# Up projections as seven products in place of eight: a residual MoE kernel on one core

## The chip, the core and the metric

The kernel runs on one core of a Trainium2 chip. The metric is device time in microseconds of one execution, as the median of three runs. TensorE multiplies into PSUM; ScalarE and VectorE read PSUM and SBUF; GpSimd works in SBUF; the SyncE queue (SP) issues the transfers.

## The reference

The input x is 2 sequences of 1024 tokens with D = 256. Layer 0 is a mixture of dense pairs (D to F = 1024 and back), layer 1 a GELU pair whose second matrix has 64 of its 256 rows chosen by sequence.

```python
def _dense(x, wi, wo):
    return jax.nn.relu(x @ wi) @ wo
s0, s1, s2 = (_dense(x, share_wi[i], share_wo[i]) for i in range(3))
out_a = _dense(x, expert_wi[type_idx], expert_wo[type_idx])          # per sequence
out_b = _dense(x, expert_wi[type_idx + 1], expert_wo[type_idx + 1])  # per sequence
expert_out = out_a * wa + out_b * wb           # softmax weights of the pair
gi = concatenate([expert_out[:, 0], s0[:, 0], s1[:, 0], s2[:, 0]])   # first token
g = softmax(relu(gi @ gate_w1) @ gate_w2)      # four weights per sequence
x = x + expert_out * g0 + s0 * g1 + s1 * g2 + s2 * g3
h = gelu(x @ fc1_w.T + fc1_b)
x = x + concatenate([h @ fc2_w.T + fc2_b, h @ experts_w[indices].T + experts_b[indices]])
```

## The kernel before

Everything is kept transposed: D or F on the 128 partitions, tokens on the columns, in four tiles of 512 tokens. D is two halves (DK = 2), F eight chunks (NF = 8). Every operand is split into a rounded high part (`*_hi`) and the remainder (`*_lo`); one product of 128x128 weights with 128x512 tokens is three matmuls: hi x hi, hi x lo and lo x hi (`product`, L369).

The work is 24 units in a fixed order: 12 of the shared pairs (three pairs, four tiles; the last two pairs in a hardware loop), 4 of the first expert, 4 of the second, 4 of layer 1. A unit walks the eight chunks. For chunk f it waits for the hidden chunk (`hid_ready`), issues the up projection of chunk f + 2 (`up`, L375: two products into one of two `hid_ps` banks) and then the down projection of chunk f (`down`, L382: two products, one for each half of D, accumulated over the chunks in `out_ps`). ScalarE makes the high part of a chunk as a relu out of PSUM (`relu`, L505), VectorE the low part (`relu_lo`, L620); in layer 1 ScalarE writes a GELU (`gelu_chunk`, L512) and VectorE splits it (`gelu_split`, L626). So there are always two chunks between an up projection and its use.

The order within each engine's queue is written by hand as a list over (unit, chunk). In the last unit of a weight set, ScalarE and VectorE split the next set chunk by chunk (`split`, L542 and L665), as the old chunks come free; SP loads the set after it into the other half of `stage`. VectorE evacuates the finished units (`take_out`, L676) and keeps all shared outputs in SBUF (`share_out`). The gate's small matmuls stand in two units of the second expert. The mixture (`mixture`, L770) is spread one or two operations a chunk over five units (`MIX_RATE`, L204). At the end the results are transposed on TensorE (`turn_y`, L400) and stored. GpSimd only makes constants. The first product waits for its operands one by one:

```python
pe.wait_ge(x_hi_done, k + 1)
if k == 0:
    pe.wait_ge(w_hi_done, 1)
pe.matmul(ps, hi_w, x_hi[:, 0, k, :], start=(k == 0), stop=False)
pe.wait_ge(x_ready, k + 1)
pe.matmul(ps, hi_w, x_lo[:, 0, k, :], start=False, stop=False)
```

## Time and profile before

| | |
|---|---|
| median of three runs | 543.09 us (542.32 to 543.65) |
| span of the profiled execution | 540.9 us |
| instructions | 6323 |
| TensorE matmuls busy | 535.1 us (99%), 2376 matmuls |
| VectorE busy | 275.6 us (51%) |
| ScalarE busy | 180.5 us (33%) |
| GpSimd busy | 0.9 us |

The span runs from the first to the last instruction of the profiled execution, whose own time is not listed apart from it; the runs' times also hold what lies around the span. A busy time is the share in which at least one instruction of the engine runs; matmuls overlap, so TensorE's is no measure of how fast it issues.

### The profile page before, as it was taken

Reading aid. Unit: us, or ns where it says so; the run is one execution under the profiler, and the core shown is the slowest. Engines: PE = TensorE matmul, PEld = TensorE weight load, DVE = VectorE, ACT = ScalarE, POOL = GpSimd, SP = SyncE. Lnnn points to the kernel's source line nnn. Section 1 sums busy time; section 2 is a strip of 40 time slices with the busy share of each in tenths; the row PEclk is TensorE's granted clock in tenths of the full one; section 3 lists DMA queues with packets and bytes.
Section 4 is the critical chain, followed back from the end, with each engine's and each line's share of the span. In section 5 each row is a group of like instructions: output and inputs, shape, how many; then the busy total and the mean of one; then the engine's idle time right before and its main releaser. Section 6 shows DMA issues by size and latency. Waiting matters only on the chain.

```text
span 540.9 us, 6323 instructions
## 1 busy us (share of the span) xinstructions
PE 535.1 (99%) x2376; PEld 442.1 (82%) x2376; DVE 275.6 (51%) x461; ACT 180.5 (33%) x310; POOL 0.9 (0%) x8
## 2 busy tenths in 40 slices
PE   8999999999999999999999999999999999999997
PEld 6888888888888888888888888888888888888885
DVE  3642545432325523334543552563569879978443
ACT  4422224322224422223422432432344464333331
POOL 0000000000000000000000000000000000000000
PEclk9999999999999999999999999999999999999999
DMA  8955000400000050000040031016000000000211
GB/s 218 210 117 157 1 2 0 134 23 1 0 0 1 2 154 0 0 0 0 0 156 0 1 101 55 0 29 127 2 0 2 0 0 21 1 1 15 64 38 40
DMA packets 52829, 22.64 MB, mean 42 GB/s; under 512 B 24388, under 2 KB 52804, under 8 KB 52804
## 3 DMA queue, kind: packets, MB, share of 16 engines
q1 hardware_dynamic: 52804, 22.31, 15.7%
q8 instruction: 16, 0.26, 0.2%
q14 instruction: 9, 0.07, 0.1%
HBM read 20.20 MB, written 2.10 MB: 41 GB/s over the span
## 4 chain that ended last, share of the span: by engine, by line
PE 97%; DMA 1%; SPq 1%; DVE 0%; ACT 0%; issue 0%
PE hid_ps L371 16%; PE out_ps L371 16%; PE out_ps L372 16%; PE out_ps L373 16%; PE hid_ps L372 16%; PE hid_ps L373 16%; DMA stage<-in_L_cond_share_wo_dram 1%; PE turn_ps L411 1%; SPq L271 0%; DVE share_out L700 0%; DVE w_lo L638 0%; PE out_ps L429 0%; PE out_ps L419 0%; PE hid_ps L411 0%; ACT w_hi L525 0%; DVE hid_lo L623 0%
## 5 line engine op out<-in xcount | busy, mean ns | idle before, releaser
L623 DVE SCALAR_TENSOR_TENSOR hid_lo<-hid_ps,hid_hi 128x512 fp32r<-128x512 f32 x160 | 110.6, 691 | 193.1 <-ACT hid_hi L510 192.8
L510 ACT ACTIVATE hid_hi<-hid_ps 128x512 fp32r<-128x512 f32 x160 | 95.6, 598 | 229.0 <-PE hid_ps L373 228.8
L371 PE MATMUL hid_ps<-x_hi,w_hi 128*128 128x512 f32 x382 | 149.9, 392 | 0.1
L371 PE MATMUL out_ps<-hid_hi,w_hi 128*128 128x512 f32 x384 | 149.4, 389 | 0.0
L373 PE MATMUL out_ps<-hid_hi,w_lo 128*128 128x512 f32 x384 | 149.4, 389 | 0.0
L372 PE MATMUL out_ps<-hid_lo,w_hi 128*128 128x512 f32 x384 | 149.4, 389 | 0.0
L373 PE MATMUL hid_ps<-x_hi,w_lo 128*128 128x512 f32 x382 | 148.7, 389 | 0.0
L372 PE MATMUL hid_ps<-x_lo,w_hi 128*128 128x512 f32 x382 | 148.6, 389 | 0.0
L371 PEld LDWEIGHTS hid_ps<-x_hi,w_hi 128*128 128x128 f32 x382 | 71.7, 188 | 15.5 <-DVE hid_lo L623 0.5
L373 PEld LDWEIGHTS out_ps<-hid_hi,w_lo 128*128 128x128 f32 x384 | 72.1, 188 | 15.0
L371 PEld LDWEIGHTS out_ps<-hid_hi,w_hi 128*128 128x128 f32 x384 | 72.1, 188 | 15.0
L372 PEld LDWEIGHTS out_ps<-hid_lo,w_hi 128*128 128x128 f32 x384 | 72.1, 188 | 14.9
L373 PEld LDWEIGHTS hid_ps<-x_hi,w_lo 128*128 128x128 f32 x382 | 71.7, 188 | 15.0
L372 PEld LDWEIGHTS hid_ps<-x_lo,w_hi 128*128 128x128 f32 x382 | 71.8, 188 | 14.4
L673 DVE TENSOR_TENSOR w_lo<-stage,w_hi 128x512 fp32r<-128x512 f32 (+2 forms) x72 | 40.9, 578 | 32.9 <-ACT w_hi L553 32.4
L553 ACT CAST w_hi<-stage 128x512 fp32r<-128x512 f32 (+3 forms) x72 | 37.6, 532 | 47.6 <-PE out_ps L373 47.6
L519 ACT ACTIVATE gelu<-hid_ps,b 128x512 f32<-128x512 f32 x32 | 22.1, 690 | 41.0 <-PE hid_ps L373 41.0
L631 DVE CAST hid_hi<-gelu 128x512 fp32r<-128x512 f32 x32 | 13.6, 424 | 20.9 <-ACT gelu L519 20.9
L633 DVE TENSOR_TENSOR hid_lo<-gelu,hid_hi 128x512 fp32r<-128x512 f32 x32 | 22.2, 692 | 1.1
L692 DVE COPY share_out<-out_ps 128x512 f32 (+1 forms) x24 | 15.5, 686 | 1.3 <-PE out_ps L373 0.2
L789 DVE SCALAR_TENSOR_TENSOR share_out<-share_out,gate 128x512 f32<-128x512 f32 x16 | 11.8, 739 | 0.1
L540 ACT COPY stage<-gelu 128x512 f32<-128x512 f32 x8 | 5.0, 623 | 11.2 <-DVE gelu L663 11.2
(63 smaller groups left out, 124.5 us busy)
## 6 DMA issues: line engine op xcount, KB each, us to landing
stage<-in_L_cond_expert_wi_dram SPq DMA_DIRECT2D x8, 512.0 KB, 4.6
stage<-in_L_cond_expert_wo_dram SPq DMA_DIRECT2D x4, 1024.0 KB, 8.1
stage<-in_L_cond_share_wi_dram SPq DMA_DIRECT2D x4, 512.0 KB, 5.0
stage<-in_L_cond_share_wo_dram SPq DMA_DIRECT2D x2, 1024.0 KB, 8.3
out_dram<-mix SPq DMA_DIRECT2D x8, 256.0 KB, 2.3
...
```

Of the source, the lines that this page charges most:

```text
L371: pe.matmul(ps, hi_w, hi_m, start=start, stop=False)
L372: pe.matmul(ps, hi_w, lo_m, start=False, stop=False)
L373: return pe.matmul(ps, lo_w, hi_m, start=False, stop=stop)
L510: act.activation(hid_hi[:, g % RING, :], hid_ps[g % 2][:, :], ACT.Relu).then_inc(hi_done, 1)
L519: act.activation(gelu[:, g % 2, :], hid_ps[g % 2][:, :], ACT.Gelu, bias=b1[:, g % NF:g % NF + 1])\
L553: op = act.copy(dst, src)
L623: dve.scalar_tensor_tensor(out=hid_lo[:, g % RING, :], in0=hid_ps[g % 2][:, :], scalar=0.0, in1=hid_hi[:, g % RING, :].bitcast(f32), op0=A ...
L631: dve.tensor_copy(hid_hi[:, g % RING, :], gelu[:, g % 2, :]).then_inc(gelu_hi, 1)
L633: dve.tensor_tensor(hid_lo[:, g % RING, :], gelu[:, g % 2, :], hid_hi[:, g % RING, :].bitcast(f32), ALU.subtract).then_inc(hid_ready, 1)
L673: op = dve.tensor_tensor(dst, src, hi.bitcast(f32), ALU.subtract)
L692: op = dve.tensor_copy(dst, ps)
L789: op = dve.scalar_tensor_tensor(out=x1, in0=a, scalar=g[:, w:w + 1], in1=c, op0=ALU.mult, op1=ALU.add)
```

## The change

Two chunks of F, the two halves of D and the two token tiles of one sequence make a 2 x 2 by 2 x 2 block product. The new kernel computes it by Strassen's scheme in Winograd's form: seven products P1 to P7 in place of eight, four sums of weight blocks (S1 to S4), four of x blocks (T1 to T4) and sums of the products. The four output blocks are 11 = P1 + P2, U2 = P1 + P6, U3 = U2 + P7, 22 = U3 + P5, 21 = U3 + P4, 12 = U2 + P5 + P3. Three PSUM banks hold them: P2 is accumulated onto P1 in the first (so block 11 is complete after the second product, and P1 alone is copied to SBUF by ScalarE before that), P6 and then P7 + P4 are in the second, P5 + P3 in the third. VectorE makes U2, U3, 22, 21 and 12 into SBUF, each from one bank and one SBUF tile.

A step is one pair of chunks and one sequence; there are 12 passes of four steps, 48 in all. In loop `it` TensorE alternates the seven up products of step it + 1 with the eight down products of step it. ScalarE makes the high parts (`high`), VectorE the low parts (`low`). GpSimd makes the weight sums and the low parts of the weights, and for the second sequence and for layer 1 the x sums and most of their low parts. The shared outputs are no longer kept in SBUF: they are written to a DRAM tensor (`held`) and read back for the mixture, whose third part ScalarE and GpSimd prepare. The passes of one sequence's experts and the mixture of each sequence stand at fixed loops (`MIX`, `MIX_EARLY`, `MIX_LATE`, `X_SUMS`, `X_SPLIT`), and the weights of layer 1 are loaded by small transfers and transposed by VectorE in loops 35 to 39. `UP_SPLIT` has 30 loops in which the up weights of a coming set are split. The rest of the kernel is rewritten around this; the core of the diff:

```diff
--- before.py
+++ after.py
@@ residual_moe_program @@
-            def up(tile, f):
-                for k in range(DK):
...
-                    mm = product(hid_ps[f % 2][:, :], w_hi[:, f, cols], w_lo[:, f, cols],
-                                 x_hi[:, tile, k, :], x_lo[:, tile, k, :], k == 0, k == DK - 1)
...
+    PASSES = [(0, 0, "share", 0), (0, 1, "share", 0), (1, 0, "share", 1), (1, 1, "share", 1),
+              (2, 0, "first", None), (3, 0, "second", None), (4, 0, "share", 2), (4, 1, "share", 2),
+              (5, 1, "first", None), (6, 1, "second", None), (7, 0, "last", None), (7, 1, "last", None)]
...
+    W_A11, W_A22, W_A12, W_S1, W_S2, W_S3, W_S4 = range(7)
+    X_B11, X_B21, X_B22, X_T1, X_T2, X_T3, X_T4 = range(7)
+    PRODUCTS = {"P1": (W_A11, X_B11, 0, True, False), "P2": (W_A12, X_B21, 0, False, True),
+                "P6": (W_S2, X_T2, 1, True, True), "P7": (W_S3, X_T3, 1, True, False),
+                "P4": (W_A22, X_T4, 1, False, True), "P5": (W_S1, X_T1, 2, True, False),
+                "P3": (W_S4, X_B22, 2, False, True)}
+    ORDER = ["P1", "P2", "P6", "P7", "P5", "P4", "P3"]
+    ORDER_FIRST = ["P1", "P2", "P6", "P7", "P5", "P4", "P3"]
+    MADE = ["11", "22", "21", "12"]
+    BLOCK = {"11": (1, 0), "12": (1, 1), "21": (0, 0), "22": (0, 1)}
...
+        MIX = {31: (0, 0), 33: (0, 1), 34: (0, 2), 36: (0, 3)}
+        MIX_LATE = {40: (1, 0), 41: (1, 2)}
+        MIX_EARLY = {41: (1, 1), 42: (1, 3)}
...
+        X_SUMS = {1: 1, 37: 2, 42: 3}
+        X_SPLIT = {1: (1, range(0, 3)), 2: (1, range(3, 7)), 37: (2, range(0, 3)), 38: (2, range(3, 7)),
+                   42: (3, range(0, 7))}
...
+            def weight_sums(m, j):
...
+                pool.tensor_tensor(s1, a21, a22, ALU.add).then_inc(w_sums, 1)
+                pool.tensor_tensor(s3, a11, a21, ALU.subtract).then_inc(w_sums, 1)
+                pool.wait_ge(w_sums, before + 1)
+                pool.tensor_tensor(s2, s1, a11, ALU.subtract).then_inc(w_sums, 1)
+                pool.wait_ge(w_sums, before + 3)
+                pool.tensor_tensor(s4, a12, s2, ALU.subtract).then_inc(w_sums, 1)
...
+            def up_low(m, j):
+                pool.wait_ge(wu_hi_done, set_count(m, j))
+                pool.tensor_tensor(wu_lo[:, j, :, :], stage_up[:, j, 1:8, :], wu_hi[:, j, :, :].bitcast(f32),
+                                   ALU.subtract).then_inc(wu_ready, 1)
...
+                pool.tensor_tensor(t2, b22, t1, ALU.subtract).then_inc(t_made[q], 1)
+                pool.tensor_tensor(t3, b22, b12, ALU.subtract).then_inc(t_made[q], 1)
...
+                pool.tensor_tensor(t4, b21, t2, ALU.subtract).then_inc(t_made[q], 1)
...
+                pool.tensor_tensor(third, third, whole, ALU.add).then_inc(part_done, 1)
...
+            for it in range(NS):
+                if it in UP_SPLIT:
+                    if UP_SPLIT[it][0]:
+                        weight_sums(*UP_SPLIT[it])
+                    up_low(*UP_SPLIT[it])
+                if it in MIX_EARLY:
+                    mixture(*MIX_EARLY[it])
...
+                if it in X_SUMS:
+                    x_sums(X_SUMS[it])
+                if it in X_SPLIT and X_SPLIT[it][0] < 3:
+                    x_lows(*X_SPLIT[it])
...
+                if name == "P1":
...
+                            pe.wait_ge(wu_ready, set_count(m, j))
+                    if s:
+                        pe.wait_ge(hid_ready, made_count(s - 1, "11"))
...
+                if s and name == "P6":
+                    pe.wait_ge(sum_done, sum_count(s - 1, "21"))
+                if s and name == "P5":
+                    pe.wait_ge(sum_done, sum_count(s - 1, "12"))
+                if name == "P2":
+                    pe.wait_ge(p1_saved, s + 1)
+                if name == "P7":
+                    pe.wait_ge(sum_done, sum_count(s, "U2"))
+                if name == "P4":
+                    pe.wait_ge(sum_done, sum_count(s, "U3"))
+                if name == "P3":
+                    pe.wait_ge(sum_done, sum_count(s, "22"))
...
+                product(up_ps[n][:, :], wu_hi[:, j, w, :], wu_lo[:, j, w, :], x_hi[:, b, op, :], x_lo[:, b, op, :],
+                        start, stop).then_inc(up_done, 1)
...
+                    pe.wait_ge(hid_ready, made_count(s, blk))
...
+                mm = product(out_ps[t][k][:, :], wd_hi[:, f, cols], wd_lo[:, f, cols], hid_hi[:, n, :],
+                             hid_lo[:, n, :], start, stop)
...
+            for name in ORDER_FIRST:
+                up(0, name)
+            for it in range(NS):
+                up(it + 1, "P1")
+                down(it, "11", 0)
...
+                up(it + 1, "P2")
+                down(it, "11", 1)
...
+                up(it + 1, "P6")
+                down(it, "21", 0)
...
+                up(it + 1, "P7")
+                down(it, "21", 1)
...
+                up(it + 1, "P5")
+                down(it, "22", 0)
+                up(it + 1, "P4")
+                down(it, "22", 1)
+                up(it + 1, "P3")
...
+                down(it, "12", 0)
+                if it == NS - 1:
+                    turn_y(1, 0)
+                down(it, "12", 1)
+            for n in range(1, 4):
+                turn_y(1, n)
...
+            def save_p1(s):
+                act.wait_ge(up_done, up_count(s, "P1"))
...
+                act.copy(p1_copy[:, :], up_ps[0][:, :]).then_inc(p1_saved, 1)
...
+                    act.wait_ge(sum_done, sum_count(s, blk))
+                    src = {"22": c22, "21": c21, "12": c12}[blk][:, :]
+                if s >= L1_STEP:
+                    g = s - L1_STEP
+                    if blk == "11":
+                        act.wait_ge(sum_done, sum_count(s, "U2"))
+                        dst = p1_copy[:, :]
...
+                    act.activation(dst, src, ACT.Gelu, bias=b1[:, f:f + 1]).then_inc(gelu_done, 1)
+                    act.wait_ge(gelu_done, made_count(g, blk))
+                    src = dst
...
+                if s < L1_STEP:
+                    act.activation(dst, src, ACT.Relu).then_inc(hi_done, 1)
...
+                act.copy(wu_hi[:, j, :, :], stage_up[:, j, 1:8, :]).then_inc(wu_hi_done, 1)
...
+                act.activation(at, at, ACT.Copy, scale=gate[:, b, 3:4]).then_inc(third_done, 1)
...
+                if s < NS:
+                    save_p1(s)
+                high(it, "12")
...
+                if it in UP_SPLIT:
+                    up_high(*UP_SPLIT[it])
+                if s < NS:
+                    high(s, "11")
+                if it in MIX_EARLY:
+                    third(*MIX_EARLY[it])
...
+                if s < NS:
+                    high(s, "22")
...
+                if it == 40:
+                    exp_of_logits(1)
+                if s < NS:
+                    high(s, "21")
+                if it in MIX:
...
+                if it in MIX_LATE:
+                    third(*MIX_LATE[it])
+                if it in X_SPLIT:
+                    x_highs(*X_SPLIT[it])
...
+            def total(s, name):
+                if name == "U2":
...
+                    out_, ps, other = u2, up_ps[1], p1_copy
+                elif name == "U3":
...
+                    out_, ps, other = u3, up_ps[1], u2
+                elif name == "22":
...
+                    out_, ps, other = c22, up_ps[2], u3
+                elif name == "21":
...
+                    out_, ps, other = c21, up_ps[1], u2
+                else:
...
+                    out_, ps, other = c12, up_ps[2], u2
+                dve.tensor_tensor(out_[:, :], ps[:, :], other[:, :], ALU.add).then_inc(sum_done, 1)
...
+            def low(s, blk):
...
+                    dve.scalar_tensor_tensor(out=hid_lo[:, n, :], in0=src[:, :], scalar=0.0, in1=hi, op0=ALU.max,
+                                             op1=ALU.subtract).then_inc(hid_ready, 1)
...
+                dve.wait_ge(part_done, n + 1)
...
+                if s < NS:
+                    total(s, "U2")
+                low(it, "12")
...
+                if s < NS:
+                    low(s, "11")
...
+                if it in MIX_EARLY:
+                    mixture(*MIX_EARLY[it])
+                if s < NS:
+                    total(s, "U3")
+                    total(s, "22")
+                    total(s, "21")
...
+                if s < NS:
+                    low(s, "22")
...
+                if s < NS:
+                    total(s, "12")
+                    low(s, "21")
...
+                if it in MIX:
+                    mixture(*MIX[it])
+                if it in MIX_LATE:
+                    mixture(*MIX_LATE[it])
+                if it in X_SPLIT and X_SPLIT[it][0] == 3:
+                    x_lows(*X_SPLIT[it])
...
+            take_out(NP - 1, 1)
```

## Rows read from the trace of the kernel before

**Rows 1.** The page: span, busy time of the engines, granted clock in 40 slices.

```profile
span 540.9 us, 6323 instructions
...
PE 535.1 (99%) x2376; PEld 442.1 (82%) x2376; DVE 275.6 (51%) x461; ACT 180.5 (33%) x310; POOL 0.9 (0%) x8
...
PEclk9999999999999999999999999999999999999999
```

**Rows 2.** Timeline of one chunk: start us, length us, engine, line, operation.

```profile
200.11 0.39 PE L373 MATMUL hid_ps<-x_hi,w_lo 128*128 128x512 f32 x1
...
200.54 0.60 ACT L510 ACTIVATE hid_hi<-hid_ps 128x512 fp32r<-128x512 f32 x1 [2.12 <-PE hid_ps L373]
...
203.26 0.60 ACT L510 ACTIVATE hid_hi<-hid_ps 128x512 fp32r<-128x512 f32 x1 [2.12 <-PE hid_ps L373]
```

**Rows 3.** Groups by line and shape: count, busy us, mean ns.

```profile
L371 PE MATMUL out_ps<-hid_hi,w_hi 128*128 128x512 f32 x384 | 149.4, 389 | 0.0
```

**Rows 4.** Timeline in the change to layer 1, where TensorE was released late.

```profile
453.00 0.69 DVE L633 TENSOR_TENSOR hid_lo<-gelu,hid_hi 128x512 fp32r<-128x512 f32 x1
...
453.75 0.49 PE L371 MATMUL hid_ps<-x_hi,w_hi 128*128 128x512 f32 x1
...
454.08 0.39 PE L372 MATMUL hid_ps<-x_lo,w_hi 128*128 128x512 f32 x1
```

**Rows 5.** Groups by line and shape, ScalarE and VectorE.

```profile
L559 ACT COPY mix<-turn_ps 128x512 f32<-128x512 f32 x7 | 4.1, 588 | 10.4 <-PE turn_ps L411 10.4
...
L645 DVE TENSOR_TENSOR x_lo<-out_ps,x_hi 128x512 fp32r<-128x512 f32 x2 | 1.4, 688 | 5.6 <-ACT x_hi L535 5.6
...
L623 DVE SCALAR_TENSOR_TENSOR hid_lo<-hid_ps,hid_hi 128x512 fp32r<-128x512 f32 x160 | 110.6, 691 | 193.1 <-ACT hid_hi L510 192.8
...
L553 ACT CAST w_hi<-stage 128x512 fp32r<-128x512 f32 x32 | 19.9, 623 | 24.4 <-PE out_ps L373 24.4
...
L789 DVE SCALAR_TENSOR_TENSOR share_out<-share_out,gate 128x512 f32<-128x512 f32 x16 | 11.8, 739 | 0.1
...
L655 DVE STREAM_TRANSPOSE gelu<-mix 128x512 f32<-128x512 f32 x6 | 4.2, 703 | 0.0
...
L519 ACT ACTIVATE gelu<-hid_ps,b 128x512 f32<-128x512 f32 x32 | 22.1, 690 | 41.0 <-PE hid_ps L373 41.0
...
L535 ACT ACT_TABLE_LOAD x1 | 1.3, 1283 | 0.7 <-PEq L859 0.7
...
L519 ACT ACT_TABLE_LOAD x1 | 1.3, 1283 | 0.0
```

**Rows 6.** Groups by line and shape, GpSimd.

```profile
L363 POOL TENSOR_SCALAR_AFFINE_SELECT ident<-ident 128x128 f32<-128x128 f32 x1 | 0.3, 292 | 0.2 <-POOL ident L361 0.2
...
L360 POOL MEMSET ones<- 128x1 f32 x1 | 0.1, 98 | 0.0
```

**Rows 7.** Timeline of the start.

```profile
4.98 0.59 ACT L535 CAST x_hi<-out_ps 128x512 fp32r<-128x512 f32 x1 [2.95 <-PE out_ps L396]
...
6.85 0.62 ACT L525 CAST w_hi<-stage 128x512 fp32r<-128x512 f32 x1 [1.28 <-DMA stage<-in_L_cond_share_wo_dram]
...
7.92 0.39 PE L478 MATMUL hid_ps<-x_lo,w_hi 128*128 128x512 f32 x1
...
10.43 0.68 DVE L623 SCALAR_TENSOR_TENSOR hid_lo<-hid_ps,hid_hi 128x512 fp32r<-128x512 f32 x1
...
11.50 0.39 PE L372 MATMUL hid_ps<-x_lo,w_hi 128*128 128x512 f32 x1
```

**Rows 8.** Timeline of the end.

```profile
535.16 1.43 DVE L700 SCALAR_TENSOR_TENSOR share_out<-out_ps,b,share_out 128x512 f32<-128x512 f32 x2 [1.52 <-PE out_ps L373]
...
535.41 0.39 PE L373 MATMUL out_ps<-hid_hi,w_lo 128*128 128x512 f32 x1
...
537.34 0.59 ACT L559 COPY mix<-hid_ps 128x512 f32<-128x512 f32 x1
```

**Rows 9.** The issues of the fc1 transfers on SP: length min/median/max.

```profile
L342 SPq DMA_DIRECT2D stage<-in_L_cond_fc_w_dram x8: 349/500/626, 361.7 to 368.9; - x8
```

More of the change, by code:

```diff
@@ L244, in residual_moe_program @@
[L244 to L262 removed]
+        GATE_STEPS = 5
@@ new lines, in mixture @@
+            def mixture(b, o):
+                whole = MIX_HOME[b][o][3]
+                if whole is None:
+                    whole = x_raw[:, b, :]
+                else:
+                    wholes = [h[3] is not None for h in MIX_HOME[0] + MIX_HOME[1]]
+                    pool.wait_ge(x_whole, sum(wholes[:4 * b + o + 1]))
+                third = MIX_HOME[b][o][2]
+                pool.wait_ge(third_done, 4 * b + o + 1)
+                pool.tensor_tensor(third, third, whole, ALU.add).then_inc(part_done, 1)
@@ L382, in down @@
-            def down(parity, f, last=False):
-                for k in range(DK):
-                    cols = slice((DK + k) * P, (DK + k + 1) * P)
-                    mm = product(out_ps[parity][k][:, :], w_hi[:, f, cols], w_lo[:, f, cols],
-                                 hid_hi[:, f % RING, :], hid_lo[:, f % RING, :], f == 0, f == NF - 1)
-                    if last and k == 0:
-                        mm.then_inc(last_half, 1)
-                mm.then_inc(down_done, 1)
-            def turn_x(n):
+                pe.matmul(ps, hi_w, hi_m, start=start, stop=False, skip_group_check=True)
```

1188 lines of the change are left out of this document (693 added, 495 removed).

## The prediction, before the result was known

> **What bounds the kernel now.** I read the page's busy times and slices first. TensorE is busy in every slice at the full granted clock (2.4 GHz), VectorE and ScalarE have half and two thirds of the span free, GpSimd does nothing [rows 1]. So only what TensorE issues, and what keeps it waiting, sets the time. Next the timeline of one chunk in mid-kernel: the relu of a chunk starts every 2.72 us (200.54, 203.26) [rows 2], and a chunk of F is 12 matmuls, so one 512-column matmul costs 2.72 / 12 = 0.2267 us. The busy mean of 389 ns [rows 3] is a pipelined length, not a cost. One product in three passes is 0.68 us; I call that a slot. The kernel has 24 units x 8 chunks x 12 = 2304 such matmuls, 522.3 us of the 540.9. The rest is start, output transposes and tail.
>
> **The prices of a wait.** The third matmul of an up product starts at 200.11 and its relu at 200.54 [rows 2]: 0.43 us from the issue of the last matmul to the reader. The chain back to TensorE shows where a wait binds in mid-kernel: a VectorE result ends at 453.00 + 0.69 = 453.69, the released matmul is recorded at 453.75, the next one at 454.08 [rows 4]. In a full stream the second matmul comes 0.23 after the first; here it comes 0.39 after the release, so a released product runs as if begun 0.16 after the release. For a release by ScalarE I take the same 0.39, with 0.45 as the other end: the first product in the start, where a cast ends at 7.47 and the second matmul issues at 7.92 [rows 7], though another wait stands there too.
>
> **What is removed.** A step of the new kernel covers two chunks and two token tiles: 7 up products and 8 down products, 15 slots or 45 matmuls where the old kernel had 48. There are 48 steps, so 2160 matmuls: 144 fewer, 144 x 0.2267 = **32.6 us less**.
>
> **What is added to each step.** TensorE's queue alternates one up product and one down product. Two up products wait for a reader of the up product just before, with only one down product between.
> - P2 adds onto P1's bank, so it waits for `save_p1`. P1's third matmul issues 0.45 after its first; 0.43 later ScalarE starts; its copy out of PSUM is 0.59 [rows 5]; 0.39 later P2's second matmul issues: 1.86. Unhindered it would be 2 x 0.68 + 0.23 = 1.59. Loss 0.27 (0.33 with 0.45).
> - P7 overwrites P6's bank, so it waits for U2 on VectorE. No row has this addition; the nearest with one PSUM and one SBUF input are 688 and 691 ns [rows 5]. 0.45 + 0.43 + 0.69 + 0.39 = 1.96, loss 0.37.
>
> Behind both waits stands the whole queue of TensorE. P4 and P3 wait in the same manner but have two or three slots between and lose nothing. Loss per step 0.65 (to 0.71); the 47 loops that hold an up step: 47 x 0.65 = **30.5 us more** (to 33.3). A step takes 10.20 + 0.65 = 10.85, the same work before took 10.88. The saving is gone before anything else is counted.
>
> One step in times from P1 is then: P1 0, P2 1.63, P6 2.99, P7 4.72, P5 6.08, P4 7.44, P3 8.80, end 10.84, a down product after each and two at the end. VectorE: U2 3.87 to 4.56, low 12, low 11, U3 to 6.63, 22 to 7.65, 21 to 9.01, low 22, 12, low 21 to 11.08, so it is free until the next U2 (3.6 us), and U3 may be 0.65 late. ScalarE: `save_p1` at 0.88, last high ends at 9.66, free for 2.1 us up to the next `save_p1`. What is put into these gaps costs nothing; what is over delays P7, P4 or P2.
>
> **Start.** The old stream runs from 11.27 (a release at 11.11, second matmul 11.50 [rows 7]) with 12 matmuls done, so 21 would be done at 13.3. The new prologue does all seven up products of step 0 with no down product between. The first x half is cast at 4.98 and the first weights are there by 6.85 [rows 7]; P1 starts near 7.5. VectorE then works nine differences and low parts of 0.69 from about 8.3 (after the copy of the second x tile), waits some 0.5 for ScalarE's casts, and only then U2: near 15.8. U3, 22 and P3 follow; 21 matmuls are done at about 19.1. **5.8 us more** (4 to 9: the four weight sums on GpSimd stand ahead of `save_p1(0)`).
>
> **Tail.** Before, the last matmul issues at 535.41 and the end is 540.9, as the last half is transposed into a second bank [rows 8]. After: 0.43, two evacuations 1.43, transpose 0.66, copy 0.59, transpose 0.66, copy 0.59, the last store 540.9 - 537.93 = 2.97, and hand-overs 0.25: 7.6. **2.1 us more.** One transpose fewer inside the stream is left out.
>
> **GpSimd's price.** No row has a two-input operation there. A 128x1 memset takes 98 ns and a one-input select of 128x128 292 [rows 6], so 0.194 per 128 columns and input. For 128x512: 0.87 if the second input is free, 1.65 if it doubles; I take 1.2 between. For 128x896 2.1 (1.46 to 2.81), for 128x128 0.4.
>
> **Places where more work than the gaps hold stands in a queue** (prices from [rows 5]):
> - Loop 2: four x casts of 0.62 on ScalarE, 2.5 in 2.1: 0.4.
> - Loop 36: mixture 2.2 after a wait for ScalarE and GpSimd, two transposes of 0.70: 0.5.
> - Loop 37: GpSimd does up low, down low, four x sums and three x lows; weight sums of 38 come 4.3 late, ScalarE's `up_high` waits for them, behind it high 11, low 11, U3, P4: 2.1, and 0.4 on the next `save_p1` (0 to 5 by GpSimd's bounds).
> - Loop 40: Exp stands between two Gelus. Before has one table load of 1283 at the start and one at Gelu; here two more, behind them high 21, the gate, `third` (which waits for the gate), then `save_p1(42)` near 5.2 in place of 0.9: 3.8, and 0.4 on U2 (1.6 in all if Exp needs no load).
> - Loops 41 and 42: an early mixture stands between low 11 and U3. From U2's end: Gelu 0.69, copy 0.62, `third` 0.62, GpSimd 1.2, three of 0.74, U3 0.69, 0.16 and hand-overs: P4 6.3 after U2 in place of 2.9. 3.4 each, and 0.7 for the late mixture and a transpose at the end of 41.
> - Loop 42: seven x casts of 0.62 behind high 21: `save_p1(44)` 3.0 late.
>
> Sum 0.4 + 0.5 + 2.5 + 4.2 + 6.8 + 0.7 + 3.0 = **18.1 us more** (11 to 24). Transfers I cost at nothing: `load_raw` issues 24 of some 0.45 (one fc1 issue 349 to 626 ns [rows 9]), about 11 us of a loop in which SP has nothing else urgent; if they took 0.75 each, the third parts of loop 34 would land late and hold ScalarE some 3 us. The weight splits lie in the gaps too: on ScalarE a 128x896 cast, 0.95 (0.62 to 1.09 as the columns go), and one of 0.62, around high 11, which isn't needed before 5.2.
>
> **The sum.** 540.9 - 32.6 + 30.5 + 5.8 + 2.1 + 18.1 = 564.8 us of span. The median of the runs, 543.09, lies 2.2 above the profiled span; I put that on: **567 us**.
>
> **The rivals.**
> A (forecast): two waits a step and crowded loops: 558 to 575. Chance 0.50.
> B: the crowded loops are mostly absorbed (GpSimd at its lower price, no table load, the delays overlapping): 549 plus up to 8. Against it: the chains of loops 41 to 43 hang on ScalarE and VectorE durations that have rows. 0.20.
> C, the other sign: TensorE doesn't lose at P2 and P7, because the release reaches it while earlier matmuls are still queued. Then the 30.5 fall away: 536.5. Faster than before if the loss is under 0.10 a step, the same up to 0.17. For it: weight loads run beside matmuls (82% beside 99% [rows 1]), so the queue does look ahead; against it: at 453.75 the matmul was recorded only after the release although matmuls ran until then [rows 4]. 0.08 faster, 0.04 about the same.
> D: GpSimd gets in VectorE's way. Low 12 reads two SBUF tensors, as GpSimd's `up_low` does, which runs from 3.04 in each of the 30 steps with a weight split. If the two exclude each other and `up_low` has its upper price, it ends at 5.85, low 12 starts 1.3 late, and P4 0.64: 30 x 0.64 = 19, so 574 to 592. With the middle price it ends at 5.1 and the slack covers it. The Trainium skill (SBUF — State Buffer, Who interferes with whom) states this exclusion: a VectorE instruction with two SBUF inputs and a GpSimd one that reads SBUF block each other for a whole instruction. The trace of before can't show it, as GpSimd works 0.9 us in all. 0.18.
>
> That fewer matmuls are issued is read from the loops, so no rival is that the work isn't removed.
>
> **How the numbers follow.** Predicted is A's sum, 567. The range goes from B's lower end, 549, to where about a third of D is taken in, 580: 0.50 + 0.20 + some 0.08 of D, 0.78. Of A alone the range is 558 to 575. About 0.3% (1.6 us) is what can be told from no change here: faster 0.08, same 0.04, slower 0.88.
>
> **What would show each step.** TensorE's 512-column matmuls: 2160, 0.2267 apart where nothing waits. In the waits, TensorE behind `save_p1` and behind U2 some 47 times each, with idle before the weight loads, and P1 to P1 10.8 to 10.9 us in a share pass. Loop 0's P1 near 19. VectorE and ScalarE waiting for GpSimd around loop 38; table loads near loop 40; gaps of 3 us in loops 41 to 43. The prediction is wrong if P1 to P1 is 10.2 to 10.4 (C), if it is over 11.3 where weights are split (D), or if the granted clock is under 1.00 after the long gaps, which is not in the sum.

## The result and the profile after

The changed kernel takes 594.31 us (median of four runs, 592.61 to 595.46) beside 543.37 for the kernel before: a ratio of 1.093, 95% interval 1.0902 to 1.0959. It is slower, as forecast, but by 51 us where 24 were forecast, and outside the range of 549 to 580.

The page of the changed kernel, beside [rows 1]:

```profile
span 590.7 us, 6796 instructions
...
PE 545.5 (92%) x2240; PEld 413.6 (70%) x2240; DVE 364.1 (62%) x542; ACT 254.1 (43%) x426; POOL 243.1 (41%) x244
...
PEclk8799999999999999999999999999999889889998
...
PE 68%; DVE 13%; issue 7%; POOL 6%; ACT 4%; DMA 1%; SPq 0%; DVEq 0%; ACTq 0%; POOLq 0%
```

TensorE is no longer busy throughout, the chain that ended last runs over the other engines for a quarter of the span, and the granted clock falls in the start and in two stretches late in the kernel. TensorE's waits, longest in total first (us, times, longest), and one of ScalarE's:

```profile
PEld up_ps L585 <- DVE u L957: 54.9, 61, 4.8
PEld up_ps L585 <- ACT p_copy L745: 23.7, 47, 3.9
...
ACT wu_hi L781 <- POOL stage_up L473: 19.8, 6, 6.4
```

The second line is P2 behind `save_p1`, 47 times. The first is P7 behind U2 and, in the crowded loops, P4 behind U3 (both are written at L957). An ordinary step, in the timeline (L585 is the first matmul of a product, L587 the third), beside [rows 2, 4]:

```profile
176.54 0.39 PE L585 MATMUL up_ps<-x_hi,wu_hi 128*128 128x512 f32 x1
...
176.99 0.39 PE L587 MATMUL up_ps<-x_hi,wu_lo 128*128 128x512 f32 x1
...
177.41 0.59 ACT L745 COPY p_copy<-up_ps 128x512 f32<-128x512 f32 x1 [2.03 <-PE up_ps L587]
...
178.06 0.50 PE L585 MATMUL up_ps<-x_hi,wu_hi 128*128 128x512 f32 x1
...
179.56 0.39 PE L585 MATMUL up_ps<-x_hi,wu_hi 128*128 128x512 f32 x1
...
180.03 0.39 PE L587 MATMUL up_ps<-x_hi,wu_lo 128*128 128x512 f32 x1
...
180.51 0.69 DVE L957 TENSOR_TENSOR u<-up_ps,p_copy 128x512 f32<-128x512 f32 x1 [3.85 <-PE up_ps L587]
...
181.26 0.50 PE L585 MATMUL up_ps<-x_hi,wu_hi 128*128 128x512 f32 x1
...
182.06 0.40 PE L585 MATMUL out_ps<-hid_hi,wd_hi 128*128 128x512 f32 x1
...
187.53 0.39 PE L585 MATMUL up_ps<-x_hi,wu_hi 128*128 128x512 f32 x1
```

P1 to P1 is 10.99 us (187.53 - 176.54). P2 (178.06) and P7 (181.26) are the released products. P6 (179.56) begins at 3.02 from P1 where 2.99 was forecast. U2 starts 0.48 after P6's last matmul, not 0.43, and the down product behind P7 begins at 5.52 from P1 where 5.40 was forecast.

From here on the time of a step is that from the copy of the P1 of the step before to its own. Most steps take 10.97 to 11.00. All excess over 10.97 in steps 2 to 47 sums to 38.7 us:

| steps | excess in us | forecast for these places |
|---|---|---|
| 26, 34, 39 | 1.2 + 1.8 + 1.8 | 0.5 |
| 40, 41 (loops 38, 39) | 5.3 + 6.1 | 2.5 |
| 42 to 44 (loops 40 to 42) | 4.7 + 7.0 + 6.7 | 14.7 |
| all others | 4.1 | 0.4 |

In loop 38 (rows of GpSimd, ScalarE, VectorE and TensorE in the order of time):

```profile
449.27 4.22 POOL L513 TENSOR_TENSOR x_lo<-mix,x_hi 128x512 fp32r<-128x512 f32 x3
...
454.83 0.45 POOL L473 TENSOR_TENSOR stage_up<-stage_up 128x128 f32<-128x128 f32 x1
...
455.31 0.94 ACT L781 CAST wu_hi<-stage_up 128x896 fp32r<-128x896 f32 x1 [6.40 <-POOL stage_up L473]
...
456.78 0.69 DVE L965 SCALAR_TENSOR_TENSOR hid_lo<-up_ps,hid_hi 128x512 fp32r<-128x512 f32 x1 [4.44 <-ACT hid_hi L773]
...
458.13 0.79 PE L585 MATMUL up_ps<-x_hi,wu_hi 128*128 128x512 f32 x1 [3.50 <-DVE u L957]
```

Read upwards: P4 waits 3.5 us for U3, U3 stands behind low 11, low 11 waits for its high part, that stands behind the weight cast on ScalarE, and the cast waits 6.4 us for the last weight sum, which GpSimd does only after the low parts of x. The forecast had this chain, with the sums 4.3 late and P4 waiting 2.1. GpSimd was late before it, though: it began the weight sums of loop 37 only after its mixture work of loop 36, and there too the cast waited.

```profile
438.44 0.94 ACT L781 CAST wu_hi<-stage_up 128x896 fp32r<-128x896 f32 x1 [2.33 <-POOL stage_up L473]
```

Loop 39 repeats it. The four low parts of x that GpSimd makes in loop 38 stand ahead of the weight sums of loop 39, and the table load for the first Gelu is in the chain; the forecast's list has neither:

```profile
462.37 5.50 POOL L513 TENSOR_TENSOR x_lo<-back,x_hi 128x512 fp32r<-128x512 f32 x4 [2.72 <-ACT x_hi L811]
...
470.18 0.94 ACT L781 CAST wu_hi<-stage_up 128x896 fp32r<-128x896 f32 x1 [4.98 <-POOL stage_up L473]
471.13 1.28 ACT L765 ACT_TABLE_LOAD   x1
...
475.14 0.79 PE L585 MATMUL up_ps<-x_hi,wu_hi 128*128 128x512 f32 x1 [4.24 <-DVE u L957]
```

P4's first matmul is recorded with 0.79 in both loops. The clock around loops 38 and 39 and in loops 41 and 42 (after PE, PEld, DVE, ACT and POOL busy come PEclk, the DMA share and GB/s):

```profile
447.00:463.00 16.00, 12.34 (x46) 9.11 (x45) 8.09 (x13) 5.85 (x11) 12.15 (x12) 0.89 0.23 35
463.00:480.00 17.00, 12.61 (x46) 9.35 (x45) 8.80 (x14) 8.70 (x13) 12.12 (x14) 0.90 0.44 140
496.00:514.00 18.00, 11.38 (x40) 8.59 (x41) 11.71 (x16) 8.09 (x13) 4.95 (x4) 0.91 0.00 1
514.00:532.00 18.00, 13.23 (x48) 9.53 (x47) 14.57 (x20) 10.00 (x18) 7.34 (x7) 0.91 0.00 0
```

Groups by line and shape, GpSimd and VectorE, beside [rows 5, 6]:

```profile
L477 POOL TENSOR_TENSOR wu_lo<-stage_up,wu_hi 128x896 fp32r<-128x896 f32 x31 | 65.8, 2122 | 220.5 <-ACT wu_hi L781 220.5
...
L957 DVE TENSOR_TENSOR u<-up_ps,p_copy 128x512 f32<-128x512 f32 x48 | 33.1, 690 | 129.3 <-PE up_ps L587 115.2 <-issue 14.1
...
L965 DVE SCALAR_TENSOR_TENSOR hid_lo<-c,hid_hi 128x512 fp32r<-128x512 f32 x120 | 101.8, 848 | 0.0
L965 DVE SCALAR_TENSOR_TENSOR hid_lo<-up_ps,hid_hi 128x512 fp32r<-128x512 f32 x40 | 27.2, 680 | 5.5 <-ACT hid_hi L773 5.5
```

The two lines of L965 are one operation on tiles of one size; it takes 680 ns where one input lies in PSUM and 848 in the mean where both lie in SBUF.

### The profile page after: what moved, and what is told of

It reads as the page before. It is cut to its first block, busy times and chain, and to the rows that moved or that the text cites. A ratio compares the mean times of both kernels' runs of the same rounds, so it can differ in the third digit from the quotient of the medians.

```text
span 590.7 us, 6796 instructions
## 1 busy us (share of the span) xinstructions
PE 545.5 (92%) x2240; PEld 413.6 (70%) x2240; DVE 364.1 (62%) x542; ACT 254.1 (43%) x426; POOL 243.1 (41%) x244
## 4 chain that ended last, share of the span: by engine, by line
PE 68%; DVE 13%; issue 7%; POOL 6%; ACT 4%; DMA 1%; SPq 0%; DVEq 0%; ACTq 0%; POOLq 0%
PE up_ps L585 14%; PE up_ps L587 11%; PE up_ps L586 11%; PE out_ps L585 11%; PE out_ps L586 10%; PE out_ps L587 10%; DVE u L957 6%; POOL x_lo L513 2%; POOL back L536 1%; DVE mix L1059 1%; DVE hid_lo L965 1%; DVE hid_lo L969 1%; DMA mix<-in_x_dram 1%; DVE mix L1062 1%; DVE c L957 1%
## 5 line engine op out<-in xcount | busy, mean ns | idle before, releaser
L585 PE MATMUL up_ps<-x_hi,wu_hi 128*128 128x512 f32 x336 | 146.4, 436 | 36.2 <-DVE u L957 24.2
L585 PE MATMUL out_ps<-hid_hi,wd_hi 128*128 128x512 f32 x384 | 152.1, 396 | 0.0
L586 PE MATMUL out_ps<-hid_lo,wd_hi 128*128 128x512 f32 x384 | 151.1, 393 | 0.0
L587 PE MATMUL out_ps<-hid_hi,wd_lo 128*128 128x512 f32 x384 | 150.7, 392 | 0.0
L773 ACT ACTIVATE hid_hi<-c 128x512 fp32r<-128x512 f32 x120 | 76.0, 633 | 157.4 <-DVE c L957 155.6
L586 PE MATMUL up_ps<-x_lo,wu_hi 128*128 128x512 f32 x336 | 133.9, 398 | 0.0
L587 PE MATMUL up_ps<-x_hi,wu_lo 128*128 128x512 f32 x336 | 133.4, 397 | 0.0
L585 PEld LDWEIGHTS up_ps<-x_hi,wu_hi 128*128 128x128 f32 x336 | 64.2, 191 | 91.5 <-DVE u L957 54.9
L957 DVE TENSOR_TENSOR c<-up_ps,u 128x512 f32<-128x512 f32 x144 | 99.5, 691 | 45.2 <-PE up_ps L587 40.7
L957 DVE TENSOR_TENSOR u<-up_ps,p_copy 128x512 f32<-128x512 f32 x48 | 33.1, 690 | 129.3 <-PE up_ps L587 115.2
L965 DVE SCALAR_TENSOR_TENSOR hid_lo<-c,hid_hi 128x512 fp32r<-128x512 f32 x120 | 101.8, 848 | 0.0
L585 PEld LDWEIGHTS out_ps<-hid_hi,wd_hi 128*128 128x128 f32 x384 | 72.9, 190 | 16.7 <-issue 0.4
L587 PEld LDWEIGHTS out_ps<-hid_hi,wd_lo 128*128 128x128 f32 x384 | 72.7, 189 | 16.4
L587 PEld LDWEIGHTS up_ps<-x_hi,wu_lo 128*128 128x128 f32 x336 | 64.4, 192 | 14.7
L957 DVE TENSOR_TENSOR u<-up_ps,u 128x512 f32<-128x512 f32 x48 | 32.5, 678 | 1.1 <-PE up_ps L587 1.1
L965 DVE SCALAR_TENSOR_TENSOR hid_lo<-up_ps,hid_hi 128x512 fp32r<-128x512 f32 x40 | 27.2, 680 | 5.5 <-ACT hid_hi L773 5.5
```

The costliest lines, as they stand in the source:

```text
L585: pe.matmul(ps, hi_w, hi_m, start=start, stop=False, skip_group_check=True)
L586: pe.matmul(ps, hi_w, lo_m, start=False, stop=False, skip_group_check=True)
L587: return pe.matmul(ps, lo_w, hi_m, start=False, stop=stop, skip_group_check=True)
L773: act.activation(dst, src, ACT.Relu).then_inc(hi_done, 1)
L957: dve.tensor_tensor(out_[:, :], ps[:, :], other[:, :], ALU.add).then_inc(sum_done, 1)
L965: dve.scalar_tensor_tensor(out=hid_lo[:, n, :], in0=src[:, :], scalar=0.0, in1=hi, op0=ALU.max, op1=ALU.subtract).then_inc(hid_ready, 1)
```

## The experiments

Each kernel but e4 and e12 does all the work of the change. Where no interval is given, one run was timed and the step times of its trace decide.

**e1 and e2: more between the two waits.** Two orders of TensorE's queue; nothing else is changed. e1 puts the two down products of the loop's end apart:

```diff
                 up(it + 1, "P1")
                 down(it, "11", 0)
+                down(it, "11", 1)
                 up(it + 1, "P2")
-                down(it, "11", 1)
+                down(it, "21", 0)
...
```

e2 has two down products behind P1 and two behind P6, none behind P2:

```diff
                 up(it + 1, "P1")
                 down(it, "11", 0)
+                down(it, "11", 1)
                 up(it + 1, "P2")
-                down(it, "11", 1)
                 up(it + 1, "P6")
                 down(it, "21", 0)
+                down(it, "21", 1)
                 up(it + 1, "P7")
-                down(it, "21", 1)
+                down(it, "22", 0)
...
```

> The two down products that stood at the end of a loop stand behind P1, so P2 has two slots between itself and P1; P7 keeps one. Theory W (two waits a step, for the copy of P1 and for U2, 0.29 and 0.46 us of the 10.97 us step): P1 to P1 falls from 10.97 to 10.68 in the ordinary loops, the wait behind the copy of P1 goes, 47 x 0.29 = 14 us less, span 575 to 579. Rival L (the step is long because GpSimd holds VectorE up): 10.97 stays, span 588 to 592. Rival M (each matmul issues slower in the new kernel, 10.97 / 45 = 0.244): 10.97 stays as well, with the matmuls evenly late.

> Two down products behind P1 and two behind P6, P2 and P6 next to each other. Theory W: both waits fall away, P1 to P1 10.2 to 10.25, 47 x 0.75 = 35 us less, span 553 to 558, still above the kernel before because of start, tail and crowded loops. Rival L and rival M: 10.97 stays, span about 590.

e1: 581.99 us, ordinary step 10.65. e2: 569.15 us, 1.0476 [1.0453, 1.0499], ordinary step 10.20, which is 45 x 0.2267. Two P1 copies in e2:

```profile
198.77 0.59 ACT L745 COPY p_copy<-up_ps 128x512 f32<-128x512 f32 x1 [1.40 <-PE up_ps L587]
...
208.97 0.59 ACT L745 COPY p_copy<-up_ps 128x512 f32<-128x512 f32 x1 [1.36 <-PE up_ps L587]
```

So the two waits are the whole loss of an ordinary step: 0.32 at P2 and 0.45 at P7, 0.77 where 0.65 was forecast. Both totals came out above what was expected, that of e2 by some ten us of span, and the step times show where: steps 40 to 44 stay as they were (16.3, 16.8, 15.6, 18.3, 17.5) and step 26 grows to 14.6. These loops aren't bound by TensorE, so a shorter queue doesn't shorten them.

**e3: weight sums first.** GpSimd does the weight sums of loops 38 and 39 one loop earlier, ahead of the x sums and the low parts of x.

```diff
-                    if UP_SPLIT[it][0]:
+                    if UP_SPLIT[it][0] and it not in (38, 39):
                         weight_sums(*UP_SPLIT[it])
...
+                if it + 1 in (38, 39):
+                    weight_sums(*UP_SPLIT[it + 1])
                 if it in X_SUMS:
                     x_sums(X_SUMS[it])
```

> GpSimd makes the weight sums of loops 38 and 39 one loop earlier, ahead of the x sums and the low parts of x; the amount of work on every engine is the same. Theory W (ScalarE waits for late weight sums, and behind it high 11, low 11, U3 and P4): the 5.3 and 6.1 us that loops 38 and 39 lose fall to 2 or less each, 7 to 10 us less, span 581 to 584. Rival L (GpSimd's reads hold VectorE up by the port, whatever the order): about the same time, 588 to 592.

589.52 us, 4.8 less than the change where 7 to 10 were expected. Step 40 falls from 16.27 to 10.95: the wait read above was the cause there. Step 41 stays at 17.2, since the low parts of x are now the late ones: a product of step 40 (P6) waits 1.6 us for them. P4 then waits 2.5 us for U3, behind a low part of block 11 that takes 2.19 beside GpSimd's low part of the weights. Step 43 is 1.4 longer.

**e4: less low part on GpSimd.** After the first set, the low parts of the up weights are made for one of seven blocks.

```diff
-                pool.tensor_tensor(wu_lo[:, j, :, :], stage_up[:, j, 1:8, :], ...
+                pool.tensor_tensor(wu_lo[:, j, 0, :], stage_up[:, j, 1, :], ...
```

> The low parts of the up weights are made for one of seven blocks only (except the first set): GpSimd's instruction shrinks from 128x896 to 128x128, the other six blocks keep stale low parts. Theory W: ordinary steps stay at 10.95 to 10.97, since the blocked low part of block 12 fits into the slack of U3; only loops 37 to 39, where GpSimd is behind, get shorter, 3 to 10 us in all, span 581 to 588. Rival L: low 12 no longer waits for GpSimd, every one of the 30 steps with a weight split gets shorter by 0.2 to 0.6 us, 6 to 19 us beside the crowded loops, and the passes without a split don't change.

587.42 us. Ordinary steps stay at 10.95 to 11.01 with and without a split, so what GpSimd holds VectorE up there costs nothing. The steps at a change of pass lose excess: 22 goes from 11.5 to 10.97, 26 from 12.2 to 10.96, 34 from 12.8 to 12.0. Steps 39 and 40 fall by 0.7 and 2.3. In step 26 the two gate terms, which read SBUF tensors, had taken 2.77 beside the 2.12 us operation; here they take 1.12.

**e5 and e8: the side work moved, TensorE's order as in the change.** e5 moves the side work of loops 25 to 43 within the lists of the other engines. e8 corrects one move (below) and adds five. The core of both:

```diff
# VectorE: gate terms behind the sums of the step
-                        gate_terms(p - 1)
...
                     total(s, "21")
+                if j == 0 and p - 1 in (0, 1, 2, 3, 5, 7):
+                    gate_terms(p - 1)
...
# GpSimd, loop 37: sums of two sets and x sums first
+                    if it == 37:
+                        x_sums(2)
+                        weight_sums(m, 1)
                     up_low(m, n)
+                    if it == 37:
+                        x_lows(2, range(0, 3))
...
# ScalarE: Relu of the first block ahead of the weight cast (e8: from loop 37)
-                if it in UP_SPLIT:
-                    up_high(*UP_SPLIT[it])
                 if s < NS:
                     high(s, "11")
+                if it in UP_SPLIT:
+                    up_high(*UP_SPLIT[it])
...
# mixtures of the second sequence
-        MIX_LATE = {40: (1, 0), 41: (1, 2)}
-        MIX_EARLY = {41: (1, 1), 42: (1, 3)}
+        MIX_EARLY = {41: (1, 0), 42: (1, 2)}
+        MIX_LATE = {41: (1, 1), 42: (1, 3)}
```

> The change with its TensorE order untouched; only side work of the other engines is moved to other places of their lists, all of it still done: VectorE's gate terms behind the four sums of the step instead of ahead of U2; ScalarE's Relu of the first block ahead of the weight cast; the scaling for the early mixtures one place earlier; GpSimd's weight sums of loops 37 to 40 ahead of the low parts of layer 1's x, whose casts come a place earlier; the four mixtures of batch 1 behind the sums or at the loop's end, the first one loop later; the seven casts and low parts of the last x spread over loops 42 and 43. Theory Q (in steps 26, 34 and 39 to 44 the added waits are long because side work stands in an engine's list ahead of the operation that TensorE waits for): steps 26, 34, 39 fall from 12.2 to 12.8 us to under 11.8, steps 40 and 41 from 16.3 and 17.1 to under 12.5, steps 42 to 44 from 15.6 to 17.9 to 12.5 to 14.5, ordinary steps stay 10.97: 566 to 573 us, some 23 under the change. Rival F (the work of these loops is simply more than the engines can do in them, so a move only shifts the wait): the sum of the steps from 39 to 46 stays within 5 us of before the move, 588 to 594 us.

> TensorE's order as in the change. The moves of e5, but the Relu of the first block goes ahead of the weight cast only from loop 37 on (in e5 that move put GpSimd's low part of the weights, 2.11 us, beside VectorE's low part ahead of U3, which took 2.11 instead of 0.68, and each split step grew by 0.5), and five more moves: in loops 41 to 43 ScalarE takes the copy of P1 ahead of the last x's casts and of the Exp, the third and fourth mixtures come about half a loop earlier, the transposes of layer 1's weights go behind the step's sums, and in step 40 U3 and the next sum go ahead of the low part of the first block. Theory Q: ordinary steps back at 10.97 with and without a split, steps 26, 34, 39 to 43 within 1.5 us of that, steps 44 and 45 together 5 us over two ordinary ones: 563 to 570 us. Rival F: steps 39 to 46 together stay within 5 us of e5's 117.8: 575 to 582 us.

e5: 590.09 us, far from the 566 to 573 of theory Q. The time lies in the range of rival F, but not for its reason: steps 39 to 46 sum to 108.1, not to within 5 of the 119.4 of the change. The places moved got shorter as Q has it (step 40 is 10.99, step 41 13.1, step 26 11.5), but each step with a weight split rose from 10.97 to about 11.5. One such step of e5 (U2 and U3 are L985, the low parts L993, GpSimd's low part of the weights L476):

```profile
241.34 0.69 DVE L985 TENSOR_TENSOR u<-up_ps,p_copy 128x512 f32<-128x512 f32 x1 [3.83 <-PE up_ps L601]
...
241.40 2.11 POOL L476 TENSOR_TENSOR wu_lo<-stage_up,wu_hi 128x896 fp32r<-128x896 f32 x1 [5.88 <-ACT wu_hi L795]
...
241.95 2.11 DVE L993 SCALAR_TENSOR_TENSOR hid_lo<-c,hid_hi 128x512 fp32r<-128x512 f32 x1
...
244.58 0.68 DVE L985 TENSOR_TENSOR u<-up_ps,u 128x512 f32<-128x512 f32 x1
...
245.31 0.50 PE L599 MATMUL up_ps<-x_hi,wu_hi 128*128 128x512 f32 x1 [0.17 <-DVE u L985]
```

This is rival D at work. Low 12 (the low part of block 12, at 241.95) takes 2.11 in place of 0.68 and ends 0.5 after GpSimd's operation does, U3 comes late, and P4 waits. U2, which reads one PSUM and one SBUF tensor, runs undisturbed. The Trainium skill (SBUF — State Buffer, Who interferes with whom) has this rule, that a VectorE instruction with two SBUF inputs and a GpSimd one that reads SBUF exclude each other; this trace agrees, 2.11 beside 0.68. In the change the two meet as follows, in an ordinary split step (17) and in one at a change of pass (18):

```profile
190.43 2.13 POOL L477 TENSOR_TENSOR wu_lo<-stage_up,wu_hi 128x896 fp32r<-128x896 f32 x1 [5.36 <-ACT wu_hi L781]
...
192.12 0.99 DVE L965 SCALAR_TENSOR_TENSOR hid_lo<-c,hid_hi 128x512 fp32r<-128x512 f32 x1
...
202.38 2.12 POOL L477 TENSOR_TENSOR wu_lo<-stage_up,wu_hi 128x896 fp32r<-128x896 f32 x1 [6.31 <-ACT wu_hi L781]
...
203.09 1.96 DVE L965 SCALAR_TENSOR_TENSOR hid_lo<-c,hid_hi 128x512 fp32r<-128x512 f32 x1
```

In the first GpSimd starts 1.7 ahead of low 12, which takes 0.99, and the slack covers it. In the second it starts 0.7 ahead, low 12 takes 1.96, and the step is 11.34.

e8: 578.78 us, 15.5 less than the change. Ordinary steps are back at 10.97 to 11.00, and steps 26, 34, 39, 40 and 41 are 11.00, 11.33, 10.98, 10.95 and 11.00: the 16.3 us of excess there are gone but for 0.4, with all the work still done. Step 40 of e8, from one P1 copy to the next, with the high part of block 11 between, which now waits only for P2:

```profile
443.79 0.59 ACT L760 COPY p_copy<-up_ps 128x512 f32<-128x512 f32 x1
...
445.43 0.60 ACT L788 ACTIVATE hid_hi<-up_ps 128x512 fp32r<-128x512 f32 x1 [0.53 <-PE up_ps L602]
...
454.74 0.59 ACT L760 COPY p_copy<-up_ps 128x512 f32<-128x512 f32 x1 [2.03 <-PE up_ps L602]
```

There Q is right. In steps 42 to 45 it is not: 17.2, 11.9, 18.2 and 16.0, together 63.2 where the change had 62.3. The wait moved within these loops, as rival F has it, and the total missed the 563 to 570 for that reason and lies in F's range. (Steps 39 to 46 of e5 sum to 108.1, not to the 117.8 of the expectation; those of e8 to 107.1.)

**e6, e7 and e9: the same moves on e2's order.** e6 has the first half of the moves, e7 all of e5's, e9 the five more of e8; ScalarE's Relu goes first in all loops, which costs nothing in this order.

> The order of e2 on TensorE (one down product or two behind each of the two waits) with the first half of the moves of e5: gate terms, Relu of the first block, early scaling, GpSimd's weight sums and layer 1's x of the first batch; the mixtures of batch 1 and the last x stay. Theory Q: steps 26, 34, 39, 40, 41 fall from 14.6, 12.8, 12.9, 16.3, 16.8 to 10.2 to 11.5 each, steps 42 to 44 stay at 15.6 to 18.3, since nothing of theirs moved: 548 to 554 us. Rival F: the wait moves on into steps 41 to 45, 562 to 569 us.

> The order of e2 on TensorE with all the moves of e5. Theory Q: the ordinary step of 10.20 (45 matmuls of 0.2267) stands, steps 26, 34, 39 to 41 at 10.2 to 11.5, steps 42 to 44 at 12 to 13.5 because VectorE has some 7.7 us of mixtures and low parts there beyond its idle time: 534 to 545 us, near or below the kernel before. Rival F: 558 to 567 us.

> TensorE's order as in e2, all the moves of e7 and the five more of e8. Theory Q: ordinary step 10.20; step 39 from 12.3 to under 11.3, step 41 from 14.0 to under 11.5, step 42 from 13.3 to under 11.5, steps 44 and 45 together from 34.5 to 24 to 27: 529 to 536 us, under the kernel before by 1 to 2.5 percent. Rival F: the excess of steps 39 to 46 stays, 542 to 548 us.

e6: 549.54 us, inside its range, with steps 26, 34, 40 at 10.9, 10.3, 9.8, but 39 and 41 at 12.3 and 12.4, and 42 to 44 hardly changed in sum (52.8, 51.4 in e2). e7: 546.59, 1.0051 [1.0033, 1.0069]. e9: 543.66, 1.000 [0.9981, 1.0018]. Both lie above what Q gave, e9 in the range of rival F: steps 42 to 45 take 63.0, 57.7 and 59.6 in the three, four ordinary steps 40.8.

**e10 and e11: what the trace of e9 names, moved.** In e9 TensorE waits 4.1 us, at the start of its loop 40, for the emptying of the output banks, which stands in loop 39 of VectorE's list:

```profile
437.60 0.77 PE L600 MATMUL out_ps<-hid_hi,wd_hi 128*128 128x512 f32 x1 [4.12 <-DVE mix L1012]
```

Parts of the two edits, against e9:

```diff
# e10, GpSimd in loop 39
+                        pool.wait_ge(out_taken[0], evacuated(0, 9))
                     up_low(m, n)
# e10, VectorE in loop 42
                     mixture(1, 2)
+                    mixture(1, 3)
# e11, GpSimd in loop 39
+                        pool.wait_ge(gate_sums[1], GATE_TERMS)
                     up_low(m, n)
# e11, ScalarE in step 40
+                    act.activation(warm_g[:, 0:1], b1[:, 0:1], ACT.Gelu)
                     high(s, "11")
```

> e9 with the places that its trace names moved: in loop 39 VectorE empties the first half of the output ahead of two transposes and GpSimd's low part of the third up weights starts behind that (TensorE waited 4.1 us for it); in loop 42 VectorE does the third and fourth mixture together ahead of U3, then the low parts of B11 and B21 at once (P1 and P2 of step 44 waited 3.0 and 0.8 us beyond their pace); ScalarE scales for the first two mixtures ahead of the first block's Gelu. Theory Q: step 42 from 16.9 to 11 to 12.5, steps 43 to 45 together from 42.6 to 36 to 39, the others as in e9: 532 to 537 us, under the kernel before by 1.2 to 2.2 percent. Rival F (the mixtures and the last x hold VectorE longer than these loops have): steps 42 to 45 together fall by less than 3 us from 59.6: 540 to 544 us.

> e9 with four moves, e10's mixtures undone: in loop 39 the transposes of layer 1's weights go to the end and GpSimd's low part of the third up weights starts behind the last gate term (e10 had put it beside the gate terms, which took 2.74 instead of 1.08); Gelu's table is asked for by a Gelu of one column ahead of the wait for U2; in loop 42 the low part of B11 goes ahead of U3; and behind the fourth mixture come the last sum and the low parts of B21 and T2. Theory Q: step 41 from 11.2 to 10.2 to 10.8, step 42 from 16.9 to 12 to 14, steps 44 and 45 from 31.2 to 28 to 30: 532 to 537 us. Rival F: whatever is moved, steps 42 to 45 together stay at 57 to 61 us: 540 to 544 us.

e10: 550.19 us, 1.0108 [1.0089, 1.0128], slower than e9 and outside both expectations. In loop 39 the gate terms now ran beside the operation that had been put off:

```profile
438.83 2.12 POOL L476 TENSOR_TENSOR wu_lo<-stage_up,wu_hi 128x896 fp32r<-128x896 f32 x1 [1.95 <-DVE mix L1014]
...
439.89 2.74 DVE L1057 SCALAR_TENSOR_TENSOR gate_part<-gw,mix,gate_part 128x256 f32<-128x256 f32 x2
...
442.69 0.50 PEld L690 LDWEIGHTS aux_ps<-ones,gate_part 128*128 128x128 f32 x2 [2.60 <-DVE gate_part L1057]
```

2.74 in place of 1.08, and TensorE's next weight load waits 2.6 for it. The two mixtures together ahead of U3 cost step 43 3.2 us and gave nothing back. e11: 541.25 us, 0.9955 [0.9941, 0.9969], the only version with all the work that is faster than the kernel before; the time is in the range of rival F. Step 42 fell by 2.0, the steps 43 to 45 by 0.6 together; asking for Gelu's table early did nothing (step 41 stays 11.2, and in it the low part of block 11 takes 2.55 beside GpSimd's operation, 2.54 in e9).

**e12: less work for VectorE.** e9 without eight of the twelve VectorE operations of the second sequence's mixtures.

```diff
-                dve.scalar_tensor_tensor(out=at, in0=at, scalar=g[:, 0:1], ...
-                dve.scalar_tensor_tensor(out=at, in0=MIX_HOME[b][o][0], scalar=g[:, 1:2], ...
+                if b == 0:
+                    ...
```

> e9, but each of the four mixtures of batch 1 leaves out two of its three operations on VectorE (eight of some 0.75 us, 6 us in all; the output lacks these terms). Rival F (VectorE's work in loops 40 to 42 is what does not fit): steps 42 to 45 fall together from 59.6 by 5 to 8 us: 536 to 539 us. Theory Q (the place of each wait, not the amount): they fall by less than 3 us: 541 to 544 us.

536.9 us, as F has it: steps 42 to 45 fall from 59.55 to 54.00, 5.6 for 6 us of work left out. The window of these steps in e9 and in e12:

```profile
434.32:493.87 59.55, 47.89 (x188) 36.90 (x188) 51.27 (x73) 34.41 (x57) 28.31 (x22) 0.91 0.17 50
```

```profile
435.33:489.33 54.00, 46.07 (x188) 35.97 (x188) 45.77 (x65) 34.34 (x56) 27.04 (x22) 0.94 0.20 56
```

VectorE (third number) is busy for 86 and 85% of both. The whole gain lies in step 44; the other three sum to 40.6 in e9 and 41.4 in e12. Step 44 in e9 and in e12:

```profile
462.71:481.66 18.95, 11.82 (x45) 8.48 (x44) 18.33 (x24) 7.17 (x13) 10.24 (x7) 0.95 0.00 0
```

```profile
463.98:476.60 12.62, 10.61 (x45) 8.01 (x44) 12.26 (x15) 7.18 (x14) 8.93 (x7) 1.00 0.00 0
```

There VectorE is busy for 97% of both, and the time went down with its work. The operations left out also stand on the chain from the mixture over x to P1 of step 44, so that chain got shorter with them; and of the 6.3 us the clock (0.95 in e9, 1.00 in e12) can make 1 at most.

## Why the prediction was right in its sign and wrong in its size

Its sum was 564.8 us of span; the profiled span is 590.7, 25.9 more.

- **Removed matmuls: right.** 336 x 3 up and 384 x 3 down matmuls are 2160, 0.2267 apart where nothing waits; e2 shows it, 45 of them in 10.20.
- **The two waits: right in kind, 0.12 short.** 0.77 a step, not 0.65, shown by e1 and e2; over the 46 steps from 2 to 47 5.5 us. Of this 0.05 is the pick-up by VectorE (0.48, not 0.43); the rest was not taken apart. Rival C is refuted by the same runs.
- **Start: 3.2 us short.** Loop 0's P1 comes at 22.26, not 19.1. P1 starts at 10.50 instead of 7.5, since the transposes of the second x half wait for their transfer ahead of it in TensorE's queue, and TensorE ran at a granted clock of 0.50 (1.2 GHz) from 16 to 20. Read from the trace; no run tried it.
- **Tail:** it ends 24.2 after the last P1 copy, 1.4 over what the sum has (10.85 + 5.44 - 0.23 + 7.6 from P1, less 0.88 to the copy, 22.8); the transposes at 582.55 and 583.91 stand inside.
- **The prices: right for an operation alone.** GpSimd takes 2.12 for 128x896 (2.1 taken), 1.28 for 128x512 alone (1.2) and 0.46 for 128x128 (0.4). Beside VectorE it takes longer: the four low parts of x in loop 38 took 5.50, 1.4 each. U2 takes 0.690; two more table loads stand near loop 40.
- **Transfers at nothing: right.** No step waits for one beyond the start.
- **The crowded places: the step that failed.** The sum had 18.1 us. In steps 2 to 47 the excess is 38.7; the sum's own parts laid end to end (19.1 to P1 of loop 0, 47 x 10.85, 24 x 0.2267 in loop 47, tail 7.6, 18.1) give 560.2 of its 564.8, so 4.6 stood for other work of the old stream, gate products and transposes, and the term was 38.7 - 4.6 - 18.1 = 16.0 short. Of that 13.3 lies in steps 26, 34 and 39 to 41 (16.3 where 3.0 were forecast), where the working was "what is put into these gaps costs nothing". It costed each late operation once, by the one TensorE wait behind it, and it took the crowded loops to be those of its list. Loop 38, with four low parts of x on GpSimd, and the table load of loop 39 are not in it: step 41 lost 6.1 where 0.4 was forecast. In loop 38 the chain was right and its lateness was not: 6.4 where 4.3 was forecast, as GpSimd came out of loop 36 late, and P4 waited 3.5, not 2.1. The trace of these loops and e3, e4 and e8 show what stood there: an operation that waits for GpSimd near the head of ScalarE's list holds all that is behind it, GpSimd lengthens VectorE's operations to two or three times their price just where the lists are full, and the lateness passes into the next loop (e3 took it from step 40, and step 41 kept it). Moving that work took 15.5 us away (e8), together with what the clock had added there.
- **Steps 42 to 44** were forecast with 14.7 and have 18.4. Three of its waits came as forecast: P2 behind the late copy 3.5 (3.8), P4 4.3 and 3.6 (3.4 each). P1 of step 44 waits 1.0, not 3.0, and the clock, which was not in the sum, adds up to 1.6 in 43 and in 44; that these two partly cancel is luck. No move ended this part. In step 44 of e9 VectorE is busy for 97% with mixtures, low parts and sums, and e12 shows that less of this work shortens the step; whether its amount binds or the chain from mixture to x to P1, e12 doesn't separate. What the gate's chain makes of step 42 (16.9 in e9, 17.2 in e12) isn't settled.
- **The clock was named and not summed.** The profile shows 0.89 to 0.91 around steps 40, 41, 43 and 44 and 0.50 in the start. 0.89 over 16 us is 3.5 us at 1.2 GHz, after TensorE had stood idle for U3; that costs 1.8 us at most. The four windows come to 6.7 at most, and are counted inside the excess above: up to that much of the 16.0 is a term that the prediction put at nothing.
- **Rival B**, that the crowded places are mostly absorbed, is the opposite of what came.
- **Rival D: the lock is there, its price was not.** It was forecast with 19 us over the 30 split steps, where e4 shows it costs nothing as long as the slack holds (e5: 0.5 a step as soon as it doesn't). In the change it costs mainly at changes of pass: low 12 takes 1.95 to 2.15 in steps 10, 18, 22 and 38, which are 0.36 to 0.57 longer, and in 26, 34 and 39 low 12 or the gate terms take 2.3 to 2.8. e4 takes 4.5 us from these seven steps.

Why did the old kernel carry the same mixtures for nothing? The same ten microseconds before and after:

```profile
450.00:460.00 10.00, 10.00 (x45) 8.08 (x44) 9.86 (x19) 3.85 (x6) 0.00 (x0) 1.00 0.09 26
```

```profile
450.00:460.00 10.00, 6.34 (x24) 4.54 (x22) 3.65 (x6) 2.57 (x4) 8.52 (x9) 0.90 0.26 41
```

Before, VectorE was busy for 9.86 of 10 us and TensorE ran on: two chunks, 24 matmuls or 5.4 us, stood between an up projection and its use. After, TensorE waits in mid-step for U2, U3 and the sum behind it, and every other operation in the lists of the three engines can stand in the way.
